# First FFN weight pieces partly behind x tiles, tiles 8 to 15 a product later, rounding at two fixed places in a quad

### Which function is being tuned?

```python
def attention(x, wq, wk, wv, wo, inv_freq):          # x: 2 x 8192 tokens of 2048
    q, k, v = [(x @ w.T).reshape(b, s, 16, 128) for w in (wq, wk, wv)]
    q, k = apply_rope(q, inv_freq), apply_rope(k, inv_freq)
    scores = einsum('bshd,bstd->bsht', q, k) / sqrt(128)   # heads against heads of one token
    attn = einsum('bsht,bstd->bshd', softmax(scores), v)
    return attn.reshape(b, s, 2048) @ wo.T

def ffn(x, weight):                                  # ternary weights, 8-bit tokens
    w_scale = maximum(mean(abs(weight)), 1e-06)
    w_quant = clip(round(weight / w_scale), -1.0, 1.0)
    a_scale = clip(max(abs(x), axis=-1, keepdims=True), 1e-08, None)
    x_quant = clip(round(x * (127 / a_scale)), -127, 127)
    return einsum('bsi,oi->bso', x_quant, w_quant) * (w_scale * (a_scale / 127))

xn = layernorm(x)
out = x + attention(xn, ...) + ffn(xn, ffn_weight)
```

### Which lines change?

Between the loads of x tiles 9 to 12 SyncE issues the loads of weight pieces 4 to 7, one behind each tile; before, all eight pieces were issued ahead of tile 8. ScalarE's sums of pieces 4 to 7 stand two groups later. The moments, cast, transposes and second peaks of tiles 8 to 15, and the two steps on the columns, stand one group later. The first token sums wait for four, six or eight pieces by what they overwrite, where all waited for eight. The FFN pieces 6 to 31 are rounded at two fixed places of a quad, behind products 6 and 2, in fourteen quads (one piece in two of them), where before they came every 3.75 products; their factors follow one or two products later.

```diff
--- before.py
+++ after.py
@@ -218,7 +218,7 @@
 
 
 NSOON, NKEYS, NEARLY = 8, 16, 28
-SUM_AT = [first(0, SQ) + 5 + 2 * p for p in range(NSOON)]
+SUM_AT = [first(0, SQ) + 5 + 2 * p + (2 if p >= 4 else 0) for p in range(NSOON)]
 SUM_AT += [first(0, SK) + 18 + 5 * p for p in range(NKEYS - NSOON)]
 SUM_AT += [first(0, SV) + 2 + (9 * p) // 2 for p in range(NEARLY - NKEYS)]
 SUM_AT += [first(1, SQ) + 3 + 2 * p for p in range(32 - NEARLY)]
@@ -226,7 +226,8 @@
 WS_AT = first(1, SQ) + WS_SLOT
 NDVE = 4
 QUANT_AT = [first(1, SQ) + 12 + 3 * k for k in range(6)]
-QUANT_AT += [first(1, SK) + 3 + (k - 6) * 15 // 4 for k in range(6, 32)]
+QUANT_AT += [first(1, SK) + 7 * r + (5, 7)[i] for r in range(14)
+             for i in range(1 if r in (0, 7) else 2)]
 PIECES_AT = {}
 for _p, _n in enumerate(SUM_AT + QUANT_AT):
     PIECES_AT[_n] = _p
@@ -240,7 +241,8 @@
 QUAD = [(0, 0), (8, 1), (0, 1), (8, 0)]
 J_ORDER = (1, 0, 2, 3)
 
-FACTOR_AT = {n + 1: k for n, k in QUANTISED.items()}
+FACTOR_AT = {n + (2 if k >= 6 and n % 7 == (first(1, SK) + 1) % 7 else 1): k
+             for n, k in QUANTISED.items()}
 
 X1, X6, X7 = range(3)
 TOKENS_AT = {first(0, SQ) + 20 + q: (0, q // 4, q % 4) for q in range(12)}
@@ -273,10 +275,10 @@
 ROW_MAX_AT = {at(h, 2 * NQ - 1, (4, 7)[b]): (h, b) for h in range(2) for b in range(2)}
 EXP_AT = {at(h, 2 * NQ - 1, (6, 7)[b]): (h, b) for h in range(2) for b in range(2)}
 PEAK0_AT = {6 + 2 * k: k for k in range(8)}
-MOM_AT = {10 + (5 * k) // 2: 8 + k for k in range(8)}
-ROUND_AT = {11 + (5 * k) // 2: 8 + k for k in range(8)}
-TURN_AT = {13 + (5 * k) // 2: 8 + k for k in range(8)}
-PEAK1_AT = {12 + (5 * k) // 2: 8 + k for k in range(8)}
+MOM_AT = {11 + (5 * k) // 2: 8 + k for k in range(8)}
+ROUND_AT = {12 + (5 * k) // 2: 8 + k for k in range(8)}
+TURN_AT = {14 + (5 * k) // 2: 8 + k for k in range(8)}
+PEAK1_AT = {13 + (5 * k) // 2: 8 + k for k in range(8)}
 
 
 _sums = [(m, k) for m in (4, 3, 1, 6, 7) for k in range(4)]
@@ -782,10 +784,12 @@
         x_load(0)
         for a in range(1, 8):
             x_load(a)
-        for p in range(NSOON):
+        for p in range(4):
             piece_load(p)
         for a in range(8, 16):
             x_load(a)
+            if 9 <= a < 13:
+                piece_load(a - 5)
 
 
         for n in range(first(0, SQ) + 20, first(0, SO)):
@@ -1227,7 +1231,7 @@
             if h == 0:
                 e.wait_ge(v_xt, 8)
                 e.wait_ge(a_xt, 8)
-                e.wait_ge(a_wa, 8)
+                e.wait_ge(a_wa, {X1: 4, X6: 6, X7: 8}[which])
             else:
                 e.wait_ge(d_as[which], 32)
                 for key in d_xl:
@@ -1531,9 +1535,9 @@
                 peak(PEAK1_AT[n])
             if n in TURN_AT:
                 turned_tokens(TURN_AT[n])
-            if n == 28:
+            if n == 29:
                 columns()
-            if n == 30:
+            if n == 31:
                 factor_columns()
             if n == WS_AT + 1:
                 weight_scale()
```

### Where does the old version spend its time?

How to read it: one execution, slowest core, us unless ns; L and a number is a source line. 1 busy time by engine, 2 the same in 40 slices (tenths; PEclk the granted TensorE clock), 3 DMA queues, 4 the chain that set the end, 5 groups by cost and what they waited for, 6 DMA issues and landing times.

```text
span 1139.5 us, 20188 instructions; the slowest of 8 cores (1128.3 to 1139.5 us)
## 1 busy us (share of the span) xinstructions
PE 1094.2 (96%) x5790; PEld 525.2 (46%) x5790; DVE 729.7 (64%) x1155; ACT 506.2 (44%) x1116; POOL 349.4 (31%) x400
## 2 busy tenths in 40 slices
PE   3897999999999999999999999999999999999997
PEld 1443544444444555544444444555544444444443
DVE  4537985444444568777766665788887455556854
ACT  4637641322224776744544536999810023342000
POOL 0002321111111332321211104656534454432543
PEclk9998999999999999999999999999999999999999
DMA  9798859786787777679999989754346799442442
GB/s 251 185 254 201 180 101 202 141 162 122 148 162 164 191 162 157 131 120 194 217 195 208 194 173 236 170 135 103 111 140 197 196 210 231 79 131 99 169 161 93
DMA packets 74074, 190.19 MB, mean 167 GB/s; under 512 B 8944, under 2 KB 16112, under 8 KB 71152
## 3 DMA queue, kind: packets, MB, share of 16 engines
q0 software_dynamic: 27648, 67.12, 38.9%
q1 hardware_dynamic: 45024, 118.54, 32.9%
q10 hardware_dynamic: 1296, 3.24, 0.8%
HBM read 225.54 MB, written 30.44 MB: 225 GB/s over the span
## 4 chain that ended last, share of the span: by engine, by line
PE 86%; DMA 7%; DVE 3%; issue 2%; SPq 1%; POOL 0%; ACT 0%; DVEq 0%; ACTq 0%; POOLq 0%
PE mm L944 36%; PE mm L1003 14%; PE sc L1003 9%; PE mm L1053 5%; DMA KV<-x 5%; PE sc L1053 5%; PE tr L1003 4%; PE av L1003 4%; PE tr L1053 3%; PE av L1053 2%; PE av L1106 1%; PE tr L1093 1%; PE sc L1078 1%; DMA R<-a 1%; DMA W<-wk 1%
## 5 line engine op out<-in xcount | busy, mean ns | idle before, releaser
L944 PE MATMUL mm<-R,W 128*128 128x512 bf16 x2048 | 456.7, 380 | 0.9 <-DMA R<-a 0.5
L944 PEld LDWEIGHTS mm<-R,W 128*128 128x128 f16 x2048 | 197.6, 98 | 227.1 <-issue 4.3
L1003 PE MATMUL mm<-R,W 128*128 128x512 bf16 x544 | 122.0, 379 | 1.0 <-ACT E L1659 1.0
L1729 ACT ACTIVATE G<-sc,nmax 128x128 f16<-128x128 f32 x256 | 90.4, 365 | 39.7 <-DVE nmax L1368 39.6
L1858 POOL TENSOR_TENSOR G<-G,rsum 128x512 f16<-128x512 f16 x64 | 66.3, 1036 | 134.5 <-DVE rsum L1377 134.5
L1890 POOL TENSOR_TENSOR KV<-KV,G 128x512 f32<-128x512 f32 x51 | 67.0, 1314 | 98.1 <-DVE G L1480 70.8
L1003 PE MATMUL sc<-R,W 128*128 128x512 bf16 x408 | 92.0, 379 | 0.0
L1003 PEld LDWEIGHTS mm<-R,W 128*128 128x128 f16 x544 | 53.0, 98 | 64.3 <-issue 1.3
L1841 POOL DMA_DIRECT2D W<-wv x54 | 28.5, 528 | 152.4 <-PE mm L1003 57.5
L1053 PE MATMUL mm<-R,W 128*128 128x512 bf16 x320 | 72.3, 379 | 0.0
L1053 PE MATMUL sc<-R,W 128*128 128x512 bf16 x288 | 66.1, 379 | 2.3 <-DVE R L1438 2.3
(11 more groups left out here) (191 smaller groups left out, 1645.0 us busy)
## 6 DMA issues: line engine op xcount, KB each, us to landing
W<-wq POOLq DMA_DIRECT2D x32, 512.0 KB, 8.0
W<-wo POOLq DMA_DIRECT2D x32, 512.0 KB, 7.0
G<-wf SPq DMA_DIRECT2D x29, 512.0 KB, 7.1
KV<-x SPq DMA_DIRECT2D x14, 1024.0 KB, 16.9
W<-wfq SPq DMA_DIRECT2D x28, 512.0 KB, 4.0
W<-wv POOLq DMA_DIRECT2D x54, 256.0 KB, 7.1
W<-wk POOLq DMA_DIRECT2D x52, 256.0 KB, 7.5
KV<-xr SPq DMA_DIRECT2D x52, 256.0 KB, 4.6
```

The source lines that it names most:

```text
L944: m = e.matmul(mm[mm_bank(n)][:], wt, mov, start=(c == 0), stop=(c == KC - 1))
L1003: last_ = e.matmul(bank, factor(h, r, kind)[:, c * 128:(c + 1) * 128], mov, start=(c == 0 and m in (1, 2, 5)), stop=(c == 7), skip_group_c ...
L1729: m = e.activation(Abuf[b % 3][:, j * 128:(j + 1) * 128], sc[b % 2][:, j * 128:(j + 1) * 128], AF.Exp, bias=nmax[:, n % 4, j:j + 1], accum ...
```

### What were the times without the change?

| | before |
|---|---|
| time, median of 2 | 1142.72 us (1142.26 to 1143.18) |
| the profiled execution's own time | 1141.07 us |
| its span, slowest core (core 4) | 1139.5 us |
| spans of the cores | 1128.3 to 1139.5 us |
| TensorE busy | 1094.2 us, 96% |
| VectorE, ScalarE, GpSimd busy | 64%, 44%, 31% |
| core 4, 60 to 80 us: TensorE busy, DMA | 20.00 us, 247 GB/s |
| core 4, 80 to 100 us: TensorE busy, granted clock | 10.14 us, 0.74 |
| core 4, 480 to 600 us: TensorE busy | 119.42 us of 120 |

### What was predicted before the run?

TensorE, busy for 96% of the span, was taken to set the time, so only its gaps could be won. 11 us from the tile 8 wait and half a microsecond from rounding gave 1142.7 - 11.5, about 1131 us (1127 to 1137 in 8 of 10).

### What happened to the run time?

New time over old: 1.0073, so slower.

| | before | after |
|---|---|---|
| median | 1142.43 us (15 runs, 1139.57 to 1156.17) | 1150.64 us (16 runs, 1147.35 to 1158.88) |
| ratio | 1 | 1.0073, 95% interval 1.0046 to 1.0100 |
| profiled execution's own time | 1141.07 us | 1149.55 us |
| spans of the cores | 1128.3 to 1139.5 us | 1127.6 to 1147.9 us |

What follows compares the result with a forecast made beforehand.

Steps and rivals of the forecast that it cites:

- Step 1: Early query products: x tile 8 lands about 8 us earlier, one product more hides 3.45 us; the 9.9 us wait goes.
- Step 2: End of the slowest core: without the tile 8 wait and its low clock, near 1128.5 us, 11 us less.
- Step 3: ScalarE's rounding passes move off products whose banks it must empty; TensorE waits 1.0 us there, so half a microsecond at most.
- The way to slower that was named: Weight pieces 4 to 7 land late, ScalarE stands some 5 us before three or four evictions; time ends near 1147 us.

### Why was the prediction wrong?

**Main cause.** The kernel got slower because the rounding of the FFN pieces ends two groups of matmuls later. SyncE issues its transfers in a fixed order, and two rows, two residual tiles and two of the last four stores (1.75 MB) stand behind the rounding. They now go out closer in front of the first load of the mixed attention values, at the end of the second half's value quads. In the slowest core that load takes 20.84 us, where the same core took 12.06 before, and TensorE waits for it 9.3 us, where no core waited over 1.1. With the new rounding places alone the kernel was 0.96% slower, and TensorE waited 3.3 to 11.2 us for this load on all eight cores. With the same places ended seven products earlier, and all else as changed, the wait fell to 0.4 us at most and the ratio from 1.0073 to 0.9968.

**Step 1, right: the wait for x tile 8 goes.** In the slowest core before, TensorE waited 9.9 us for this tile. It was said that four weight pieces less ahead of its load and one product more in front of its transposes outweigh that. After the change the transposes of tile 8 start with no wait on any core, and the four fastest cores end at 1127.6 to 1133.9 us. The load of the tile gained more than the forecast 8 us: in core 4 it took 22.3 us before and 7.3 after.

**Step 2, wrong: with this wait gone "the slowest should end near 1128.5", 11 us less.** The forecast took away one wait and assumed that nothing else would end last in the cores that had it. With the loads and tiles changed alone, the kernel is as fast as before (ratio 0.9996, 0.9964 to 1.0029). This is what the runs show of where the 11 us go:
- The rest of the query products. Weight pieces now stand between x tiles: from 60 to 118 us the loads of x tiles in core 7 took 24.1 us in the median, where they had taken 8.6, and one took 32.78. TensorE of this core, the slowest, waits 3.8 us for the cast of that tile, where behind tile 8 it had not waited, and 1.9 us more pass at the low clock. All tiles are one product nearer to the first quad, and four cores wait 1.4 to 1.9 us there for VectorE's first sum of partial products. From 100 to 170 us TensorE was busy 68.3 to 70.0 us before and is busy 65.0 to 68.8 us after.
- The quads with rounding. The DMA engines are busy 99% from 500 to 690 us in the kernel before (core 4). With loads and tiles changed alone a piece was issued at 639.02 us in the slowest core and rounded only at 656.66; ScalarE stood 9.80 us in front of it, and TensorE 4.7 us behind ScalarE's copy of a bank. Before, the longest such wait was 1.0 us. With the piece loads cut to an eighth, in both kernels, that wait is gone and the change of loads and tiles brings about 4 us. That these 4 us are what the full loads take back is likely, but the intervals are too wide to show it.
- The rest, about 6 us of the 11, does not appear even then. The slowest core of that kernel waits 4.1 us for the mixed values and 1.8 us for the sum of partial products.

**Step 3, wrong in sign: rounding off the bank copies "brings half a microsecond at most".** The new places alone cost 0.96%, some 11 us. The bound on the gain was read from TensorE's 1.0 us of waits for ScalarE's copies, and that wait is still 1.0 us or more on every core. The step looked only at what ScalarE has in front of it and put what waits for the end of the rounding at nothing. The last place moved from 96 to 98 groups behind the first key product of the second half, and SyncE's next issues wait for it.

**The way to slower that was named did not happen.** It was weight pieces 4 to 7 that land late and hold ScalarE up in front of its evictions, 1147 us in all. From 60 to 155 us, where these pieces are summed, ScalarE waits for no piece on any core and TensorE for no copy of ScalarE. That 1147 is near the measured 1150.64 is luck.

**What stays open.** Why 1.9 us less lead and two stores make the load 8.8 us longer. In core 7 the DMA engines were busy only 54% from 670 to 675 us, where they had been full before, so transfers were handed over late while there was room; but that is some 2 us of work, and not 8.8. Ending the rounding earlier was run only together with the changed loads and tiles, so what it does by itself is not shown. Nor is it shown why the pieces land later once tile 8 no longer holds cores up. The first key quad started between 157.7 and 168.1 us on the eight cores before, and between 155.4 and 163.9 us after, each counted from its own core's start, so they are a little closer in time when they all load at their limit. This would fit, but no run shifted the cores against each other with all else alike.

In the 35 us around the late load (670 to 705 us), queue 0, that of GpSimd's weight loads, took 48.0% of the core's 16 DMA engines and SyncE's queue 1 46.2%. This agrees with what the Trainium skill states ("DMA: Bandwidth & Descriptors", section "Issuing engines are not separate DMA queues"): DMAs started by different engines run on the same 16 DMA engines and interleave.

### What carries over to other kernels?

When work is moved to better places, list who waits for its last piece, not only who stood behind each piece: two groups at the end cost 1% here, and no gain from the better rhythm could be seen. A wait that is removed early can come back as others where the DMA engines are already full; price it on the slowest core with the other waits left in. Moving a late load to the front of its queue helps only if what it overtakes is not needed as soon: here TensorE waited for the overtaken transfers instead.

### What did the runs show of the hardware?

- The same kind of load, 1 MB of mixed values, took 5.3 to 22.7 us by what was queued around it. In core 7, 1.9 us less lead of 1.5 MB of loads, and 256 KB of stores moved behind them, went with 8.8 us more.
- One core's DMA engines were 99% busy at 197 GB/s from 500 to 690 us; with the short piece loads they were 78% busy at 138 GB/s. Engines that show as busy then move far less than the 393 and 400 GB/s of the last two slices (0.9 us each) before 705 us in core 7 of the changed kernel.
- A wait of 9.3 us was followed by 16 matmuls in 5.27 us, where 3.45 us is usual: about 1.8 us more, with a granted clock of 0.50 in the first 3.4 us. A wait of 3.8 us in the same core was followed by the same 0.50 for 3.4 us, and by 48 matmuls in 12.24 us where 10.36 is usual.
